# The last third of a two-layer kernel laid out anew: weight buffers, routing bank, order of the pairs' work, early expert turns, an end in quarters

## The diff under test

- w1s has four buffers instead of two, w2s three; VectorE copies a tile's matrices four and two tiles ahead instead of three and one. x3 has a buffer for each pair.
- The logits and ranks of the routing go to PSUM bank 3, apart from the memory's banks; the turned rows of the expert tiles use bank 0 alone instead of 0 and 3; the memory and gates of pair 1 use banks 6 and 7.
- The turns of the eight first expert matrices stand in the last body of gradients; ScalarE copies all eight out of PSUM.
- Pair 1's memory stands between the steps of pair 0's routing; its merge, norm and routing stand between pair 0's expert tiles. VectorE's routing and placing are split into pieces, and all of the next pairs' work has other tile numbers.
- Sums of gathered rows, norms and store of a pair come later: the last norm of a pair stands two pairs later, and is written in place and stored from y. For the last pair, gather order, sums, norms and stores go by quarters of two tiles.

```diff
-        turn_bank = lambda n: (0, 1, 2, 3, 6, 7)[n % 6]
+        turn_bank = lambda n: n % 4
+        memory_bank = lambda k: 6 if k == 1 else 4
+        gate_bank = lambda k, n: 6 if (k, n) in ((0, 0), (0, 1), (1, 1)) else 4
+        logits, ranks = banks(3)[:, 0:NT * E], banks(3)[:, P:P + NT * E + E]
...
-        w1s = part("middle", "w1s", 2, FH + 4)
-        w2s = part("middle", "w2s", 2, FH + D)
+        w1s = part("middle", "w1s", 4, FH + 4)
+        w2s = part("middle", "w2s", 3, FH + D)
...
-        x3 = [part("front", f"x3_{o}", T) for o in range(2)] + [over("x3_2", "x_tc", 0, T)[:, :]]
+        x3 = [part("front", f"x3_{o}", T) for o in range(2)] + [over("x3_2", "x_tc", 0, T)[:, :], part("middle", "x3_3", T)]
...
             def gather(k):
                 for c in range(len(CHUNKS)):
                     pool.wait_ge(s2(f"os_stored{c}"), 16 * (k + 1))
-                if k >= 1:
-                    pool.wait_ge(s2("stored"), 16 * k)
-                for a in range(2):
-                    for t in range(NT):
+                for t in range(NT):
+                    for a in range(2):
                         pool.indirect_dma_start(got[:, a, t * D:(t + 1) * D], None, os_d[k % 2],
-                                                bass.IndirectOffsetOnAxis(idx[:, k, a, t:t + 1], 0)).then_inc(s2("gathered"), 16)
+                                                bass.IndirectOffsetOnAxis(idx[:, k, a, t:t + 1], 0)).then_inc(s2(f"gathered{t // 2}"), 16)
             scatter(0)
             for k in range(PAIRS):
                 if k >= 1:
+                    if k >= 2:
+                        pool.wait_ge(s2("y_sum"), 16 * (k - 1))
                     gather(k - 1)
                 if k + 1 < PAIRS:
                     scatter(k + 1)
+            pool.wait_ge(s2("y_sum"), 16 * (PAIRS - 1))
             gather(PAIRS - 1)
...
+            def route_ranks(k):
+
                 dve.wait_ge(s2("route"), 8 * k + 5)
...
+
+            def place_tables(k):
+
+                done = lambda n: dve.wait_ge(s2("place"), 16 * k + n)
                 done(11)
...
+
+            def place_shares(k):
+
+                done = lambda n: dve.wait_ge(s2("place"), 16 * k + n)
                 dve.tensor_tensor(second_of, chosen, wide3(slot[:, 1, :]), ALU.is_equal).then_inc(s2("place"), 1)
...
             def first_weights(g):
-                if g >= 2:
-                    dve.wait_ge(s2("hT"), 4 * (g - 1))
-                dve.tensor_copy(w1s[:, g % 2, :], w1e.rearrange("p e f -> p (e f)")[:, bass.ds(expert(g) * (FH + 4), FH + 4)])\
+                if g >= 4:
+                    dve.wait_ge(s2("hT"), 4 * (g - 3))
+                dve.tensor_copy(w1s[:, g % 4, :], w1e.rearrange("p e f -> p (e f)")[:, bass.ds(expert(g) * (FH + 4), FH + 4)])\
                     .then_inc(s2("w1s"), 1)
             def second_weights(g):
-                if g >= 2:
-                    dve.wait_ge(s2("os"), g - 1)
-                dve.tensor_copy(w2s[:, g % 2, :], w2e[:, :, :].rearrange("p e f -> p (e f)")[:, bass.ds(expert(g) * (FH + D), FH + D)])\
+                if g >= 3:
+                    dve.wait_ge(s2("os"), g - 2)
+                dve.tensor_copy(w2s[:, g % 3, :], w2e[:, :, :].rearrange("p e f -> p (e f)")[:, bass.ds(expert(g) * (FH + D), FH + D)])\
                     .then_inc(s2("w2s"), 1)
...
+            def fourth_sum(k, ts):
+                for q in sorted({t // 2 for t in ts}):
+                    dve.wait_ge(s2(f"gathered{q}"), 64 * (k + 1))
+                if ts[0] == 0:
+                    dve.wait_ge(s2("place"), 16 * (k + 1))
+                    if k:
+                        dve.wait_ge(s2("stored"), 16 * k)
+                for n, t in enumerate(ts):
                     at = slice(t * D, (t + 1) * D)
-                    if a == 0:
-                        if t == 0:
-                            dve.wait_ge(s2("place"), 16 * (k + 1))
-                        dve.scalar_tensor_tensor(out=y[:, at], in0=got[:, 0, at], scalar=w_ab[:, k, 0, t:t + 1], in1=x3[k % len(x3)][:, at],
-                                                 op0=ALU.mult, op1=ALU.add).then_inc(s2("y_sum"), 1)
-                    else:
-                        if t == 0:
-                            dve.wait_ge(s2("y_sum"), 16 * k + NT)
-                        dve.scalar_tensor_tensor(out=y[:, at], in0=got[:, 1, at], scalar=w_ab[:, k, 1, t:t + 1], in1=y[:, at],
-                                                 op0=ALU.mult, op1=ALU.add).then_inc(s2("y_sum"), 1)
-                if a and ts[-1] == NT - 1:
-                    dve.wait_ge(s2("y_sum"), 16 * k + 2 * NT)
+                    dve.scalar_tensor_tensor(out=y[:, at], in0=got[:, 0, at], scalar=w_ab[:, k, 0, t:t + 1], in1=x3[k][:, at],
+                                             op0=ALU.mult, op1=ALU.add).then_inc(s2("y_sum"), 1)
+                for n, t in enumerate(ts):
+                    at = slice(t * D, (t + 1) * D)
+                    dve.wait_ge(s2("y_sum"), 16 * k + 2 * ts[0] + n + 1)
+                    dve.scalar_tensor_tensor(out=y[:, at], in0=got[:, 1, at], scalar=w_ab[:, k, 1, t:t + 1], in1=y[:, at],
+                                             op0=ALU.mult, op1=ALU.add).then_inc(s2("y_sum"), 1)
+                dve.wait_ge(s2("y_sum"), 16 * k + 2 * ts[-1] + 2)
...
+            def tail_stats(name, ts):
+                k, q = PAIRS - 1, ts[0] // 2
+                for t in ts:
+                    dve.bn_stats(stat6[:, 1, t, :], y[:, t * D:(t + 1) * D]).then_inc(s2(name + "_stats"), 1)
+                dve.wait_ge(s2(name + "_stats"), NT * k + 2 * q + 2)
+                for t in ts:
+                    dve.bn_aggr(stat2[:, 1, t, :], stat6[:, 1, t, :]).then_inc(s2(name + "_var"), 1)
+
...
             merge(0, 0)
-            experts(4)
-            experts(6)
+            experts(8)
+            experts(10)
             merge(0, 1)
-            experts(8)
+            experts(12)
             third_sum(0)
             norm_stats("x3", 0, 0, x3[0], every)
-            experts(10)
+            experts(14)
             norm_apply("x3", 0, 0, x3[0], x3[0], every)
-            experts(12)
-            experts(14)
             route(0)
+            route_ranks(0)
             place(0)
+            place_tables(0)
+            place_shares(0)
             merge(1, 0)
-            merge(1, 1)
-            third_sum(1)
-            norm_stats("x3", 0, 1, x3[1], every)
-            norm_apply("x3", 0, 1, x3[1], x3[1], every)
             dve.wait_ge(once("b_loaded"), 16 * len(bias_loads))
+            dve.wait_ge(s2("e_odd"), E // 2)
             held = {}
...
             hold(0)
-            for g in range(3):
+            for g in range(4):
                 first_weights(g)
-            second_weights(0)
+            for g in range(2):
+                second_weights(g)
+            merge(1, 1)
             for k in range(PAIRS):
                 nxt, far, prev = k + 1, k + 2, k - 1
                 for j in range(MT):
                     g = MT * k + j
-                    if j == MT - 3 and nxt < PAIRS:
+                    if j == MT - 5 and nxt < PAIRS:
                         hold(nxt)
-                    if g + 3 < PAIRS * MT:
-                        first_weights(g + 3)
-                    if g + 1 < PAIRS * MT:
-                        second_weights(g + 1)
-                    if nxt < PAIRS:
-                        if j == 1:
+                    if g + 4 < PAIRS * MT:
+                        first_weights(g + 4)
+                    if g + 2 < PAIRS * MT:
+                        second_weights(g + 2)
+                    if k == 0:
+                        if j == 0:
+                            third_sum(1)
+                        if j in (1, 2):
+                            norm_stats("x3", 0, 1, x3[1], (first, last)[j - 1])
+                        if j in (3, 4):
+                            norm_apply("x3", 0, 1, x3[1], x3[1], (first, last)[j - 3])
+                        if j == 7:
+                            route(1)
+                        if j == 8:
+                            route_ranks(1)
+                        if j == 10:
+                            place(1)
+                        if j == 11:
+                            place_tables(1)
+                            place_shares(1)
+                        if j == 14:
+                            merge(2, 0)
+                        if j == 18:
+                            merge(2, 1)
+                        if j == 20:
+                            third_sum(2)
+                        if j in (21, 22):
+                            norm_stats("x3", 0, 2, x3[2], (first, last)[j - 21])
+                    if k >= 1 and nxt < PAIRS:
+                        if j in (0, 1):
+                            norm_apply("x3", 0, nxt, x3[nxt], x3[nxt], (first, last)[j])
+                        if j == 5:
                             route(nxt)
-                        if j == 3:
```

(221 more changed lines are left out.)

195 lines of the change are left out of this document (110 added, 85 removed).

## The program it belongs to

```python
# memory and attention gate each other; x2 is the input of the layer-1 attention
om  = silu(x2 @ w1.T + b1) @ w2.T + b2            # memory, w1 and w2 after the gradient step
x3  = layernorm(x2 + gate(swa @ lin1.T, om @ lin2.T))   # gate by sigmoids (in the kernel: tanh)
# mixture of experts, top 2 of E = 8, hidden size 512
logits = x3 @ Wr.T + br
for each token: its two best experts e, shares softmax over the two
    moe += share_e * (relu(x3 @ W1[e].T + b1[e]) @ W2[e].T + b2[e])
y   = layernorm(x3 + moe) * gamma + beta
out = layernorm(x3 + y)
```

## The kernel as it stood

| | before |
|---|---|
| time, median of 3 (lowest to highest) | 1589.13 us (1586.68 to 1596.11) |
| the profiled execution's own time, its span | 1593.03 us, 1591.0 us |
| mean granted TensorE clock of the span | 0.833 |
| busy: TensorE matmul, weight load | 1137.2 us (71%), 735.0 us (46%) |
| busy: VectorE, ScalarE, GpSimd | 831.5 us (52%), 555.2 us (35%), 217.3 us (14%) |
| last gradient matmul; first expert matmul; last expert matmul | 1117, 1217, 1541 us from the start |

### Its profile

How to read it: one execution, slowest core, us unless ns; L and a number is a source line. 1 busy time by engine, 2 the same in 40 slices (tenths; PEclk the granted TensorE clock), 3 DMA queues, 4 the chain that set the end, 5 groups by cost and what they waited for, 6 DMA issues and landing times. The chain is left out here.

```text
span 1591.0 us, 30124 instructions
## 1 busy us (share of the span) xinstructions
PE 1137.2 (71%) x12753; PEld 735.0 (46%) x12753; DVE 831.5 (52%) x2002; ACT 555.2 (35%) x1022; POOL 217.3 (14%) x280
## 2 busy tenths in 40 slices
PE   1685647978976978966978967487855887868760
PEld 1334424456433556423456425342434585767750
DVE  1473165771485781395771393414344354767464
ACT  0332215234435224435224432231332454445430
POOL 4000010000030000030000030002030307034403
PEclk9987657977987996997996995788877898989885
DMA  3220002000002000002000005000012113122211
GB/s 89 68 46 3 2 13 56 28 2 17 1 0 69 27 3 17 1 0 67 30 2 17 1 0 176 4 14 0 14 61 83 37 50 115 42 69 76 80 45 36
DMA packets 64191, 58.27 MB, mean 37 GB/s; under 512 B 16321, under 2 KB 51961, under 8 KB 63993
## 3 DMA queue, kind: packets, MB, share of 16 engines
q1 hardware_dynamic: 59960, 47.96, 10.3%
q0 software_dynamic: 4096, 8.40, 1.7%
HBM read 28.84 MB, written 21.63 MB: 32 GB/s over the span
## 5 line engine op out<-in xcount | busy, mean ns | idle before, releaser
L2586 PE MATMUL PS<-xt,middle 128*128 128x128 f32 x736 | 110.5, 298 | 41.9 <-DVE middle L1318 33.8
L482 POOL TENSOR_TENSOR dzsum<-dzsum,front 128x512 f32<-128x512 f32 x32 | 50.4, 1574 | 562.5 <-DVE front L998 562.5
L2586 PEld LDWEIGHTS PS<-xt,middle 128*128 128x128 f32 x736 | 98.6, 208 | 52.2 <-issue 38.6
L2017 PE MATMUL PS<-middle,late_host 128*32 128x512 f32 x960 | 107.5, 600 | 7.2 <-ACT middle L1526 4.2
L2596 PE MATMUL PS<-middle,hT 128*128 128x128 f32 x736 | 106.5, 293 | 0.0
L1830 ACT ACTIVATE hT<-PS,middle 128x128 f32<-128x128 f32 x368 | 104.8, 377 | 4.0 <-PE PS L2596 2.5
L2596 PEld LDWEIGHTS PS<-middle,hT 128*128 128x128 f32 x736 | 99.5, 208 | 6.9 <-issue 6.9
L548 POOL DMA_INDIRECT middle<-os_d,idx x64 | 62.7, 980 | 200.7 <-DMA os_d<-middle 180.9
L1318 DVE COPY middle<-middle 128x516 f32 x92 | 39.7, 433 | 78.0 <-ACT hT L1830 74.9
L1966 PE MATMUL PS<-middle 32*32 32x64 f32 (+1 forms) x3072 | 52.2, 231 | 35.9 <-issue 35.9
L2293 PE MATMUL PS<-w,front 128*128 128x512 f32 x64 | 38.3, 683 | 42.0 <-DVE front L998 42.0
(11 more groups left out here) (455 smaller groups left out, 2513.4 us busy)
## 6 DMA issues: line engine op xcount, KB each, us to landing
middle<-v_pad SPq DMA_DIRECT2D x64, 135.0 KB, 2.9
xs_d<-_attn_hidden_states_dram SPq DMA_DIRECT2D x2, 1472.0 KB, 9.2
middle<-xs_d SPq DMA_DIRECT2D x4, 576.0 KB, 5.4
os_d<-middle SPq DMA_DIRECT2D x4, 576.0 KB, 3.9
x_tc<-_attn_hidden_states_dram SPq DMA_DIRECT2D x4, 512.0 KB, 4.0
x_d<-front SPq DMA_DIRECT2D x4, 512.0 KB, 2.6
x2T_d<-xe SPq DMA_DIRECT2D x4, 512.0 KB, 3.6
swaT_d<-front SPq DMA_DIRECT2D x4, 512.0 KB, 2.9
```

Source lines behind the costliest of these rows:

```text
L482: pool.tensor_tensor(dzsum[:, :], dzsum[:, :], dz[:, t % 2, :], ALU.add).then_inc(s("dzsum"), 1)
L2017: mm = pe.matmul(banks(bank)[DH * c:DH * c + DH], tap_w[:, c, FIRQ[k] + q, :], vs[:, c, b, at:at + L], start=(q == 0), stop=(4 * q + 3 == k))
L2586: mm = pe.matmul(banks(1 + g % 2)[:, m * P:(m + 1) * P], w1s[:, g % 2, m * P:(m + 1) * P], xt[:, g % 3, :], start=True, stop=True)
```

## On the chip

Change in run time: -5.5%.

| | before | after |
|---|---|---|
| time, median (lowest to highest) | 1591.72 us (1586.68 to 1596.11), 4 runs | 1506.15 us (1499.51 to 1507.6), 4 runs |
| ratio, 95% interval | | 0.9454 (0.9418 to 0.949) |
| span of the profiled execution | 1591.0 us | 1497.5 us |

A forecast was written before the change was run, and what follows sets the result against it. Bounds in turn: a TensorE-ScalarE-VectorE chain to pair 0's scatter, TensorE alone in the expert turns, then 16 gathers and serial norms. Front 4 + expert turns 35 + end 11 = 50 us, giving 1539 us, 8 in 10 between 1515 and 1567.

The forecast's parts named there:

- the size of the expert turns: Expert turns: waits and the colder matmuls after them mostly removed, 45 us, less 10 for GpSimd; net 35 us.
- 10 us were given back for GpSimd: Expert turns: a pair shorter than about 57 us would wait for GpSimd, which gathers then scatters in one row; 10 us.
- Splitting VectorE's routing and moving the rank two to four tiles on: Expert turns: named with four weight buffers and later gathered sums as removing most waits, together 45 us.
- Last gradients: Eight expert turns move into the last gradients, where TensorE waits anyway; no separate gain or cost in the sum.
- Front: Before the first expert tile: pair 1's memory and gates go ahead of pair 0's rank, delaying it; gain 4 us.
- End: After the last tiles: gathers stay at 22.7 us; the 21.8 us behind them shrink to about 10.8 in quarters; gain 11 us.
- The rival, slower by waits that only move: Scatter starts about 12 us later, VectorE's pair 1 work moves waits into the expert turns: 1600 us; slower given 0.04.

## Looking back

### Why the prediction fell short: direction right, the expert turns mis-sized

**The main cause.** The kernel became 5.5% faster, three quarters of it (64.4 of 88.3 us) in the expert turns, which fell from 324.6 to 260.2 us. Three parts of the change give this; the first two were measured one on top of the other, and the third is what is left:

| expert turns, one execution each | length | TensorE idle | TensorE busy | granted clock |
|---|---|---|---|---|
| kernel before | 324.6 us | 66.1 us | 258.5 us | 0.89 |
| deep weight buffers | 297.4 us | 48.8 us | 248.6 us | 0.89 |
| and the gathered sums, norms and stores at later tiles | 275.7 us | 32.7 us | 243.1 us | 0.91 |
| and the rest of the new order, the changed kernel | 260.2 us | 26.7 us | 233.4 us | 0.97 |

So the deep buffers give 27.2 us, the later sums 21.7 us, and the rest 15.5 us: pair 1's work at other places, and the routing and memory in separate banks. The rest was not split further. The timed runs go the same way: 1591.72 us before, 1560.7 us with the deep buffers alone, 1532.13 us with the later sums and the end in quarters as well, 1506.15 us with the whole change.

**The step that failed: the size of the expert turns, 35 us forecast, 64.4 measured.** The forecast counted 45 us of waits removed and gave 10 back. It went wrong in three places, which overlap.

- A tile of 2.07 us was taken as TensorE's own pace. It was not. With two buffers for the first weights the next copy had to wait for the relus of the tile two before, and the matmul for that copy: early in the last pair tiles alternated between 1.97 and 2.33 us, with a wait of 0.20 us for the copy in every second one, and the 2.07 us came from later in the same pair, where the pace lay between. With four buffers the tile takes 1.90 us. The wait is too small to be noticed singly. The Trainium skill, "Perfetto Trace Analysis", Identifying Performance Opportunities, says that consistent bubbles, the same gap repeating on the engine that should be saturated, can mean too few buffers for the next tile. The trace agrees: changed order with two buffers, 2.14 us a tile; with deep buffers, 1.90.
- 45 us were counted as the sum of two wait rows, 33.8 us for copied first weights and 11.3 us in front of the memory, "with the colder matmuls after each wait" in the same figure. The idle time alone fell by 39.3 us, and TensorE's busy time by another 25.1 us, which had to be counted beside it. Some 20 of these are the clock, which was low behind long waits: behind the longest, 9.0 us, groups of eight matmuls took 1.9 us instead of 1.1. The 20 us are an estimate: a mean of 0.89 between 1.2 and 2.4 GHz puts 71 of the 324.6 us at the lower level, and 0.97 about 16 of the 260.2 us; TensorE was busy for 53 and 14 us of them and at 2.4 GHz would have needed half. The mean of 0.89 was there to be read and was not used. Left out of the sum were also 12.6 us of waits for the ranks, which fell to 2.2 us.
- 10 us were given back for GpSimd, on the ground that a pair shorter than 57 us would wait for its gathers and scatters. No run shows this 57 us: the changed kernel's pairs took 65 us in the mean, and the one unbroken row of 16 gathers and 16 scatters took 44.4 us. TensorE waited for scattered rows once, 6.1 us ahead of the last pair. There the scatter began 0.6 us behind the last gather, as soon as VectorE had placed the pair; with the routing in one piece, and so placed earlier, it followed after 0.3 us and the wait was 3.2 us.

**Where the gain was thought to lie.** Splitting VectorE's routing and moving the rank two to four tiles on was named as a source. With deep buffers the splitting and spacing give nothing that the runs can tell: put back in one piece, the kernel took 1504.05 us against 1506.15, with 4.4 us more of waits for the ranks (6.6 instead of 2.2 us) made up for elsewhere. The later sums, named in the same sentence, did give 21.7 us: with deep buffers alone TensorE stood still for 8.6 us in one place, because VectorE, ahead of taking an answer out of PSUM, waited for gathered rows.

**Last gradients: not in the sum, 2.7 to 6.4 us.** The prediction put the early expert turns into waits and so gave them no cost, which is right, but no gain either. They gave one. TensorE waited there for VectorE before each gradient step, up to 2.0 us at a time, and its granted clock was 0.87: one group of 16 matmul instructions of 512 columns averaged 825 ns. With turns of the identity alone added in those waits, work that nobody reads, they averaged 599 ns, the stretch went from 77.54 to 71.13 us (clock 0.87 to 0.96), and the kernel gained 0.41% (0.17 to 0.65%). Not all 6.4 us are sure: with the deep buffers alone, which leave this stretch as it was, it took 73.89 us at 0.91.

**Front: right mechanism, 7.7 us instead of 4.** Pair 1's memory ahead of pair 0's rank did delay the scatter, by 6.4 us against the first matmul behind the gradients. But before, the tiles did not wait for the scatter: pair 1's norm and turns ran up to 1215 us. With these gone from the front, TensorE waited 25.21 us for the scattered rows and was still earlier.

**End: 9.7 us for 11.** Sums, norms and stores by quarters shorten what follows the gathers, as forecast; taken over beside the buffers, without the rest of the new order, they brought the end from 49.7 to 40.3 us.

**The rival, slower by waits that only move.** The kernel did not become slower, and pair 0's scatter started 6.4 us later, not 12. But waits did move: with the deep buffers alone the 33.8 us for copied first weights went, and TensorE's idle time fell by only 17.2 us, with 11.9 us of new waits for VectorE to take answers out of PSUM. The later sums then took those down to 5.9 us. VectorE's 185 to 192 us of work in the expert turns stayed.

### What to carry to other kernels

Before calling a steady pace an engine's own, look at two or three tiles in a row: a small wait that returns every second tile can be a buffer count, as here, and times the number of tiles it is a term of the sum. Count cold matmuls beside the waits, from the granted clock of the stretch, not inside them. Before a few us are put down to an edit, see what the same stretch took in other runs that left it alone. And in an in-order stream, ask first which work waits for a far event (a gather, a store): moving that later paid 21.7 us here, while splitting and spacing the routing, with deep buffers there, paid nothing that could be measured.

### What the runs showed of the hardware

Turns on TensorE held its granted clock up here. Eight groups of four turns, 0.60 us each and set among ordinary matmuls, took the granted clock of the last gradients from 0.87 to 0.96 and a group of the matmuls around them from 825 to 599 ns. From the first group of turns to the last the clock stood at 1.00, which is 2.4 GHz. Three traces without the turns have 0.87, 0.91 and 0.87 in this stretch, four with them 0.96. The Trainium skill, "TensorE: Matmul & The Clock Gate", Part 4 (PE-mode transpose), says that turns do not count as busy for the clock in the way that matmuls do. In this stretch the measurement says otherwise. The trace lists the turns as matmuls and does not show in which mode they ran. Whether turns alone, without matmuls between them, would do so was not tried.
